# Eight products with zeros ahead of TensorE's wait for the turned second parts, in the attention of a two-layer kernel

**Trace summary.** One profiled execution on the slowest core, in us unless ns is written; L12 is line 12 of the kernel. 1 busy time (PEld: TensorE's weight loads), 2 busy tenths in 40 slices (PEclk: granted clock), 3 DMA queues, 4 the chain that ended last, 5 costly groups with the idle time before them and its releaser, 6 DMA issues. The chain is left out here.

```text
span 1741.4 us, 35810 instructions
## 1 busy us (share of the span) xinstructions
PE 1538.9 (88%) x13586; PEld 1382.0 (79%) x13586; DVE 1218.3 (70%) x2439; ACT 923.2 (53%) x1530; POOL 575.3 (33%) x681
## 2 busy tenths in 40 slices
PE   3899999899881999998599998999989999899995
PEld 2798888887870999998488887888878888788874
DVE  3698797897883888887546657666576665666655
ACT  3565564564642666764355534555345553455533
POOL 0166475564664344444211112111122101211121
PEclk9798796897995899999799999999999999999997
DMA  4687696886963655552222331223412234122340
GB/s 117 120 161 133 142 171 138 144 149 132 168 120 100 217 163 158 169 167 75 64 52 53 61 87 40 64 54 61 87 40 64 54 61 87 40 50 44 61 75 25
DMA packets 376521, 172.79 MB, mean 99 GB/s; under 512 B 321182, under 2 KB 364831, under 8 KB 376224
## 3 DMA queue, kind: packets, MB, share of 16 engines
q1 hardware_dynamic: 366944, 145.24, 40.5%
q0 software_dynamic: 9408, 25.27, 4.5%
HBM read 65.21 MB, written 29.44 MB: 54 GB/s over the span
## 5 line engine op out<-in xcount | busy, mean ns | idle before, releaser
L1742 ACT ACTIVATE c_prob<-c_ps_s,c_nmax 128x128 f32<-128x128 f32 (+7 forms) x64 | 74.5, 1164 | 201.1 <-DVE c_nmax L2011 201.1
L2087 DVE TENSOR_TENSOR c_hl<-c_sq,c_hh 128x512 fp32r<-128x512 f32 x128 | 88.3, 690 | 78.7 <-ACT c_hh L1782 78.7
L1869 PE MATMUL c_ps_o<-c_vh,c_pth 128*128 128x256 f16 x544 | 123.4, 274 | 16.3 <-issue 11.4
L498 ACT ACTIVATE a_prob<-a_ps_s 128x1024 f32<-128x1024 f32 x80 | 82.0, 1025 | 88.5 <-PE a_ps_s L680 88.5
L922 DVE TENSOR_REDUCE a_mx<-a_ps_s 128x16 f32<-128x1024 f32 (+2 forms) x80 | 97.4, 1218 | 41.3 <-PE a_ps_s L622 29.4
L1689 POOL TENSOR_TENSOR c_ve<-c_mv,g_eps 128x1 f32<-128x1 f32 x64 | 27.4, 428 | 296.2 <-DVE c_mv L2081 296.2
L1706 POOL TENSOR_TENSOR c_fve<-c_fmv,g_eps 128x4 f32<-128x4 f32 x16 | 5.1, 317 | 359.7 <-DVE c_fmv L2060 359.7
L1870 PE MATMUL c_ps_o<-c_vl,c_pth 128*128 128x256 f16 x544 | 122.9, 274 | 0.0
L90 PE MATMUL c_ps_s<-c_xh,c_eh 128*128 128x512 f32 (+3 forms) x320 | 120.4, 376 | 2.7 <-DVE c_el L2027 1.5
L2011 DVE TENSOR_REDUCE c_nmax<-c_ps_s 128x1 f32<-128x128 f32 (+7 forms) x64 | 81.8, 1285 | 55.4 <-PE c_ps_s L1859 55.4
L1463 POOL DMA_INDIRECT x<-b_x,b_ids x78 | 78.5, 1006 | 115.4 <-DVE b_x L1426 100.5
(11 more groups left out here) (333 smaller groups left out, 5438.7 us busy)
## 6 DMA issues: line engine op xcount, KB each, us to landing
b_w<-in_mw1b_dram SPq DMA_DIRECT2D x39, 514.0 KB
b_xin<-routed SPq DMA_DIRECT2D x39, 258.0 KB, 3.1
a_raw<-in_xT_dram SPq DMA_DIRECT2D x32, 256.0 KB, 3.4
a_rows<-in_x_dram SPq DMA_DIRECT2D x16, 512.0 KB, 4.5
c_x<-x SPq DMA_DIRECT2D x16, 512.0 KB, 4.2
out_dram<-c_r POOLq DMA_DIRECT2D x16, 512.0 KB, 3.4
raw_w<-in_mw_dram SPq DMA_DIRECT2D x8, 512.0 KB
routed<-t_pad SPq DMA_DIRECT2D x9, 258.0 KB, 2.6
```

Of the source, the lines that this page charges most:

```text
L1869: pe.matmul(out, pth[u % 2][:, at + t, :], vh[:, t, :], start=t == 0, stop=False)
```

**Starting point.**

- time, median of 3: 1738.58 us (1738.43 to 1741.18)
- profiled execution: time: 1743.39 us
- profiled execution: span of the trace: 1741.4 us
- mean granted TensorE clock: 0.932
- busy, share of the span: TensorE, VectorE, ScalarE, GpSimd: 88%, 70%, 53%, 33%

**Reference program.**

```python
initial, remaining = hidden_states[:, :256], hidden_states[:, 256:]
comp = relu(initial @ W1 + b1) @ W2 + b2
comp = comp.reshape(B, 64, 4, D).mean(axis=2)
remaining_out = cross_attn(remaining, comp, Wq, Wk, Wv, Wo)       # 16 heads of 16
initial_out = causal_self_attn(initial, Wq, Wk, Wv, Wo)
x = layernorm(x + concatenate([initial_out, remaining_out], axis=1))
```

**Change tried.** A matrix of zeros is added beside the matrix of ones. In each unit, before TensorE waits for the turned second parts, it multiplies the zeros with the ones eight times and adds the products to the first 128 columns of `OUT`, so the sums stay what they were.

```diff
+IDLE_PRODUCTS = 8
...
                         for got_in, turned, parts_of in ((pth_in, pth, (0, 1, 2)), (ptl_in, ptl, (0, 1))):
+                            if turned is ptl:
+                                for _ in range(IDLE_PRODUCTS):
+                                    pe.matmul(OUT[:, 0:P], c["none"][:, :], c["all"][:, :], start=False, stop=False, skip_group_check=True)
                             pe.wait_ge(got_in[n % 2], 16 * (n // 2 + 1))
...
-    c["before"], c["all"] = keep("before", [P, P], BF16), keep("all", [P, P], BF16)
+    c["before"], c["all"], c["none"] = (keep(name, [P, P], BF16) for name in ("before", "all", "none"))
...
                 dve.memset(c["all"][:, :], 1.0)
+                dve.memset(c["none"][:, :], 0.0)
```

**Predicted.** It took TensorE at its low clock as the bound, VectorE being fuller at full clock. 1738.6 us plus 16 us cost minus 30 us gain made about 1725 us, range 1700 to 1752.

**Outcome.** Change in run time: -0.83%.

| | before | with the change |
|---|---|---|
| time, median of 5 each | 1738.58 us | 1724.15 us (1719.68 to 1730.13) |
| ratio to before, 95% interval | | 0.9917 (0.9894 to 0.9939) |
| profiled execution: time, span | 1743.39, 1741.4 us | 1719.68, 1717.6 us |
| mean granted TensorE clock of the span | 0.932 | 0.955 |

The change makes the kernel 14.4 us faster. The profiled execution with the change is the fastest of the five, and the profiled one of before is 4.8 us over its median, so the two traces differ by 23.8 us, not by 14.4. The profile explains a somewhat larger gain than the median shows.

The account below looks back on a forecast made before the run.

Parts of the forecast that it names:

- What bounds the stage: First stage: TensorE paces it at low clock, about 120 us, at most 60 us recoverable; VectorE fuller at full clock.
- What starts a slow stretch: TensorE's idle waits for turned second parts: 11 over 1 us, each may start a slow 5 to 20 us.
- What the change leaves: Other falls of TensorE's clock follow waits for the attended tile, which the change leaves; no size given.
- The gain, 30 us for half of the slow time: If the filled waits keep TensorE's clock up in half of the slow time, 30 us come back.
- The price, 16 us: Eight products per unit, 0.47 us, cost 38 us over 80 units; about 16 us added after hiding and absorption.
- Half of the price is absorbed: Beyond 5 us hidden in waits, perhaps half is absorbed: at full clock TensorE has 4.5 us idle in 50.
- The way to the other side: Clock falls as before, eight products cover under half a 1.1 us wait; only cost left, about 1757 us; slower 0.28.

**Why the prediction was right.**

The main cause of the 14.4 us gain (ratio 0.9917, 0.9894 to 0.9939) is TensorE's clock. In the profiled executions it stood at 1.2 GHz for 133.8 us of the first stage before and for 42.7 us with the change, and its mean from 60 to 500 us rose from 0.87 to 0.97. Over half of what went, 58 us before and nothing after, lay in stretches at that clock right behind a wait for the turned second parts, the place that the change fills. The prediction had 1725 us; 1724.15 were measured. The mechanism was right in the main, but that the number came so near is partly luck, as the sizes below show.

- **What bounds the stage.** It said that TensorE sets the pace where its clock is low, and that 120 us at half rate were lost time to the extent of 60 us. That holds: 133.8 us of slow time were found unit by unit. A batch has 20 units; the five that begin two units behind the first two turns from batch to batch took 36.8 and 36.6 us at clocks of 0.68 and 0.72, and with the change they take 29.8 and 29.6 us at 1.00. At the third turn it is 37.8 and 34.2 us. It also said that VectorE is the fuller engine at the full clock. That was read from one window of 50 us and does not hold everywhere: in a middle unit at clock 1.00 TensorE was busy for 5.43 of 5.43 us and VectorE for 4.93.
- **What starts a slow stretch.** It took the idle wait for the second parts as the start, with 11 waits of over 1 us, each good for a slow stretch of 5 to 20 us. In part: the 11 are all waits there, five of them over 1 us, and six of the 11 were followed by a slow stretch, of 3 to 17 us; behind two idle waits of 1.22 us the clock stayed up. With the eight products moved behind the wait, one wait at a turn stays idle for 0.99 us and the clock falls there as it did, and the kernel takes 1731.5 us against 1737.8, about 40% of the gain by the ratios. Its median clock over the span is 0.949, between 0.931 without the products and 0.954 with the change, so part of what the products do for the clock does not need the wait filled. And the clock also falls without a wait. With 17 products of 8 columns in the same place and of the same length, 0.42 us, it fell to a mean of 0.78 in a unit in which TensorE was never idle, and the kernel took 1745.8 us against 1737.8 (ratio 1.0064, 1.0029 to 1.0099). So busy time alone does not give the gain; what the change has more of is streamed columns, 1,024 in a unit against 136, with fewer weight loads, 8 against 17.
- **What the change leaves.** It said that the slow stretches behind waits for the attended tile would stay. Half right: slow stretches that begin at or within 3 us behind a wait for that tile (a unit's attention output) came to 41 us before and to 20.5 us with the change, 10 us of it at the third turn. The waits of the router's products for that tile fell from 5.3 us with a longest of 2.1 to 2.2 us with a longest of 0.7, and the slow time right behind them from 13.7 to 3.4 us; but at the first two turns a stretch of 3.4 us now follows a shorter wait for the same tile, 0.47 and 0.68 us, two units later. Why the waits became shorter was not tried by itself; the units ahead of them no longer ran at the slow clock.
- **The gain, 30 us for half of the slow time.** Mis-sized, too small: in the traces 91.1 of 133.8 us went, 68%, which is worth up to 46 us.
- **The price, 16 us.** Too small as well: the trace between units 0 and 79 became 25.2 us shorter, so if the clock gave 46 us, about 20 went into the price. A unit with TensorE as the fuller engine pays 0.44 us (5.43 us became 5.87), close to the 0.47 us used. Another eight products, sixteen in all, took 0.45 us more in those units and 1738.4 us in all, which gave the whole gain back with a clock of 0.99. In the traces the gain was thus 16 us and the price 4 us above the forecast, 12 us net. But the two traces differ by 23.8 us and the medians by 14.4, so most of these 12 us are not in the medians. That 14 us, the difference of two terms that were both too small, met 14.4 is luck in part, with timed runs of the change that spread over 10 us.
- **Half of the price is absorbed.** In size about right: some 20 us were paid of the 35 us that 80 units at 0.44 us would cost. What absorbs it was not foreseen. With products only in the middle nine units of a batch, where the clock was at 1.0, the kernel took 1733.2 us against 1738.2 (ratio 0.9970, 0.9947 to 0.9993): they cost nothing in sum. TensorE, without them quicker in the middle, seems to come too early for its inputs at the turn: with products only around the turn it sat idle there for 1.07 us. The two units ahead of each turn took 12.8, 14.3 and 12.5 us and take 11.0 with the products in every unit, wide or narrow, and with narrow ones in the middle and wide ones around the turn the time is the same 0.9917 of before.
- **The way to the other side.** It was that the clock falls as before, since eight products cover less than half of a 1.1 us wait, with 1757 us. The waits became shorter as well, at most 0.6 us idle where it was 2.3, and behind an idle 0.45 us the next products ran at the full clock, so it did not come true. The kernel with 17 narrow products came nearest to it: the price was paid, little of the clock came back (a median of 0.937 over the span against 0.931), and it was slower than before.

The Trainium skill, "TensorE: Matmul & The Clock Gate", section "What's actually happening", states that a monitor sets the array's clock by how busy the array has been, at half rate or in full. The two levels agree with the rows: a window within a slow stretch before, 168.9 to 185.8 us, reads 0.50, and the units 22 to 26 with the change read 1.00. "Perfetto Trace Analysis", section "Matmul Optimizations", also of the Trainium skill, advises products back to back in batches, as the engine scales with its use. The runs agree in direction, 0.87 to 0.97; in the kernel with narrow products, though, back to back alone was not enough, at 0.90.

What stays open: the slow time differs from one execution to the next. In the trace with the change the third turn still has a slow stretch (34.2 us against 29.8), the timed runs spread over 10 us at clocks of 0.949 to 0.955, and no run here sets apart what starts each fall. With products only around the turn the kernel took 1730.6 us against 1738.2; how much they would give without the stall that they leave in the last two units of a batch is not known, and the five units behind the third turn of that trace were slower than before (40.6 against 37.8 us). Whether the columns or the fewer weight loads make the wide products better than the narrow ones was not set apart.

**What to carry to other kernels.**

Where TensorE's clock swings between its levels and TensorE is the fuller engine at the low one, wide products on zeros in a wait that is there anyway can pay; here 17 narrow ones cost the same time as eight wide ones and won nothing. Price them in units at the full clock (here 0.44 us for eight) and stop when the clock is near 1.0: eight gave 0.8%, sixteen nothing. And look at what a slower engine does later: a delay in the easy part of a loop can take away a stall in its hard part, so that it costs nothing in sum, as the products in the middle units did here.

**What the runs showed of the hardware.**

- Products of zeros count for the clock: with eight products of a matrix of zeros in each unit the mean clock of the stage rose from 0.87 to 0.97, and with sixteen to 0.99.
- Short idle waits can be followed by a fall of the clock, and need not be: behind idle times of 0.92, 0.99 and 1.13 us before it fell to 0.50 for 13 to 17 us, behind two of 1.22 us it stayed at 1.00.
- Busy time in the records does not tell the clock: 7.62 of 7.62 us busy in a unit with narrow products, at a clock of 0.78, and 29.80 us with 27.38 busy at 1.00 with the change.
- Seventeen products of 8 columns, each with a weight load of 128 x 128, took 0.42 us, 25 ns each, eight of 128 columns 0.44 us, 55 ns each.
